# An MLP of two experts: from every token through both, batch by batch, to all tokens sorted by expert in nine pieces

## The diff under test

All four batches finish their attention first. Each batch's tokens are then written to a buffer in memory (x_rows). Early in the kernel, each token's place among all 1024 is worked out from the mask: tokens of expert v from the front, those of expert l from the back, in 9 x 128 places, so that no piece of 128 places holds both. A scatter of token numbers to these places gives the list rows_of. For each of the nine pieces (UNITS) an indirect DMA gathers its 128 rows, which are normed, transposed and multiplied with the weights of the piece's one expert; where these lie in w_up and w_down is read from a register. The matmuls are turned around: the 128 tokens are stationary and 345 weight columns move; the hidden features are therefore transposed (six of 115) before the down matmuls. An indirect DMA scatters the finished rows to the output. The hidden features are padded to 690 instead of 704 for each expert.

```diff
-FP = 704
-NFE = FF // P
-NF = 2 * NFE + 1
+FP = 690
+NF = 6
+FC = FP // NF
+GROUP = 4
+UNITS = GROUP * S // P + 1
...
-        one("square3", ACTE, 0.9, "cdense.out")
-        one("rstd3", POOL, 1.0, "square3")
-        one("norm3", DVE, 0.8, "rstd3")
-        one("miT", PE, 0.44, "norm3", take=1)
-        one("miT.out", DVE, 1.4, "miT", ends=["miT"])
-        for i in range(NF):
-            one("hidden", PE, 1.73, "miT.out", *gone("down", 1, 1), j=i, take=1, at=LOADED["mlp"])
-            one("tanh", ACTE, 0.38, ("hidden", i), *far("silu", b * NF + i - TANHS), j=i)
-            one("silu", DVE, 0.86, ("tanh", i), j=i, ends=[("hidden", i, 0)])
-        for n in range(NT):
-            one("down", PE, 4.75, ("silu", NF - 1), j=n, take=1)
-            one("down.out", DVE, 0.42, ("down", n), j=n, ends=[("down", n, 0)])
+        one("store", SP, 0.7, "cdense.out")
+        if b % GROUP < GROUP - 1:
+            continue
+        for u in range(UNITS):
+            at_once = [("store", b - k, 0) for k in range(GROUP)] if u == 0 else []
+            one("gather", POOL, 1.2, *at_once, ("rows", -1, 0), j=u)
+            one("square3", ACTE, 0.6, ("gather", u), j=u)
+            one("rstd3", POOL, 1.0, ("square3", u), j=u)
+            one("norm3", DVE, 0.4, ("rstd3", u), j=u)
+            one("miT", PE, 0.25, ("norm3", u), j=u, take=1)
+            one("miT.out", ACTE, 0.38, ("miT", u), *([("up", 2 * (u - 4) + 1)] if u >= 4 else []), j=u, ends=[("miT", u, 0)])
+            for h in range(2):
+                k = 2 * u + h
...
-            for name, b, n in order[DVE]:
-                if name == "down.out":
-                    wait(done["down.out"], b, n + 1)
-                    sp.dma_start(t["out"][b][:, n, :], X[:, b, n, :]).then_inc(out_stored.sem, 16)
+            wait(done["ids"], 0)
+            sp.dma_start(rows_of[:], token_at.rearrange("(u p) o -> p (u o)", p=P), allow_slow_non_contiguous=True).then_inc(rows_known.sem, 16)
+
+            def store(b, _):
+                wait(done["cdense.out"], b)
+                r_ = S * (b % GROUP)
+                sp.dma_start(x_rows[b // GROUP][r_:r_ + S].rearrange("(n p) d -> p n d", p=P), X[:, b]).then_inc(sent[b].sem, 16)
...
+            def ids(_, __):
+
+                pool.wait_ge(sorting_loaded.sem, 2 * 16)
+                pool.wait_ge(rows_empty.sem, 16)
+                wait(done["rank.out"], 0)
+                for i in range(BATCH * NT):
+                    pool.indirect_dma_start(token_at, bass.IndirectOffsetOnAxis(ap=place_int[:, i:i + 1], axis=0), token_ids[:, i:i + 1], None)\
+                        .then_inc(done["ids"].sem, 16)
+
+            def gather(b, u):
+                g = b // GROUP
+                wait(done["rows"], 0)
+                for k in range(GROUP):
+                    wait(sent[GROUP * g + k], 0)
+                pool.indirect_dma_start(sorted_x(g, u), None, x_rows[g], bass.IndirectOffsetOnAxis(ap=rows_in[:, g, u:u + 1], axis=0),
+                                        bounds_check=GROUP * S - 1, oob_is_err=False).then_inc(gathered[u].sem, 16)
...
+            def scatter(b, u):
+                g = b // GROUP
+                wait(done["down.out"], g, u + 1)
+                pool.indirect_dma_start(t["out"], bass.IndirectOffsetOnAxis(ap=rows_of[:, UNITS * g + u:UNITS * g + u + 1], axis=0),
+                                        sorted_x(g, u), None, bounds_check=BATCH * S - 1, oob_is_err=False).then_inc(out_stored.sem, 16)
...
+            def silu(b, k):
+                g, (u, h) = b // GROUP, divmod(k, 2)
+                no = g * 2 * UNITS + k
+                gate, up = (bank(i)[:, 0:3 * FC] for i in place["up", b, k])
+                part = hidden(g, u)[:, 3 * FC * h:3 * FC * h + 3 * FC]
+                wait(done["tanh"], 0, no + 1)
+                if k >= 4:
+                    wait(done["hT"], g, k - 3)
+                dve.scalar_tensor_tensor(part, tanh[:, no % TANHS, :], 1.0, gate, ALU.add, ALU.mult).then_inc(half_silu.sem, 1)
                 wait(half_silu, 0, no + 1)
-                dve.tensor_tensor(H[:, i, :], H[:, i, :], psum[:, S:2 * S], ALU.mult).then_inc(done["silu"].sem, 1)
...
+                dve.tensor_tensor(part, part, up, ALU.mult).then_inc(done["silu"].sem, 1)
...
+            def expert_of(g, u):
+
+                if (g, u) not in whose_:
+                    wait(done["rank.out"], 0)
+                    k = UNITS * g + u
+                    whose_[g, u] = pe.value_load(whose_int[0:1, k:k + 1], min_val=0, max_val=1)
+                return whose_[g, u]
+
+            def miT(b, u):
+                g = b // GROUP
+                wait(done["norm3"], g, u + 1)
+                out = claim(place["miT", b, u][0], done["miT.out"], g, u + 1)
+                for c in range(DC):
+                    last = nc.tensor.transpose(out[:, P * c:P * c + P], sorted_normed(g, u)[:, P * c:P * c + P], ident)
+                last.then_inc(done["miT"].sem, 1)
+
+            def up(b, k):
+                g, (u, h) = b // GROUP, divmod(k, 2)
                 pe.wait_ge(up_loaded.sem, 2 * 16)
-                wait(done["miT.out"], b)
-                out = claim(place["hidden", b, i][0], done["silu"], b, i + 1)
-                for k in range(2):
+                wait(done["miT.out"], g, u + 1)
+                e = expert_of(g, u)
+                out = [claim(i, done["silu"], g, k + 1) for i in place["up", b, k]]
+                for part in range(2):
                     for c in range(DC):
...
+                        at = e * (2 * FP) + (FP * part + 3 * FC * h)
+                        last = mm(out[part][:, 0:3 * FC], sorted_T(g, u)[:, c, :], w_up[:, c, bass.ds(at, 3 * FC)], c == 0, c == DC - 1)
+                last.then_inc(done["up"].sem, 1)
+
+            def turned_hidden(b, k):
+                g, (u, h) = b // GROUP, divmod(k, 2)
+                wait(done["silu"], g, k + 1)
+                out = claim(place["hT", b, k][0], done[f"hT.out{h}"], g, u + 1)
+                for i in range(3):
+                    at = FC * (3 * h + i)
+                    last = nc.tensor.transpose(out[0:FC, P * i:P * i + P], hidden(g, u)[:, at:at + FC], ident)
+                last.then_inc(done["hT"].sem, 1)
+
+            def down(b, u):
+                g = b // GROUP
+                pe.wait_ge(down_loaded.sem, 16)
+                for h in range(2):
+                    wait(done[f"hT.out{h}"], g, u + 1)
+                e = expert_of(g, u)
+                out = claim(place["down", b, u][0], done["down.out"], g, u + 1)
                 for i in range(NF):
-                    last = mm(out[:, 0:D], H[:, i, P * n:P * n + P], w_down[:, i, :], i == 0, i == NF - 1)
+                    last = mm(out[:, 0:D], hidden_T(g, u)[0:FC, i, :], w_down[0:FC, bass.ds(e * (NF * D) + D * i, D)], i == 0, i == NF - 1)
                 last.then_inc(done["down"].sem, 1)
```

More of the change, by code:

```diff
@@ L62, in constants, with sorting @@
     return out
[L69 to L72, removed]
+def sorting():
+    out = np.zeros((P, R_ALL), np.float32)
+    i, tile = np.arange(P), np.arange(BATCH * NT)
+    out[:, R_LT:R_LT + P] = i[:, None] < i[None, :]
+    out[:, R_ONE:R_ONE + P] = 1.0
+    out[:, R_END:R_END + 8] = P * UNITS - 1 - (P * (tile % (GROUP * NT))[None, :] + i[:, None])
+    out[:, R_GROUP:R_GROUP + 8] = P * UNITS * (tile // (GROUP * NT))[None, :]
+    out[:, R_UNIT:R_ALL] = P * np.arange(UNITS)[None, :]
+    return out
+PE, ACTE, DVE, POOL, SP = "pe", "act", "dve", "pool", "sp"
+LAG = {PE: 0.2, ACTE: 0.1, DVE: 0.1, POOL: 0.15, SP: 2.0}
+LANDS = {"gather": 2.5, "ids": 9.0}
+START = (0.0, 45.7, 52.5, 115.3)
+PULL = 0.001
+EXPS = ("p2s", "p2c")
 LOADED = {"in": (5.0, 11.0, 13.0, 20.0), "gate": 9.0, "qkv": 18.0, "late": 24.0, "mlp": 36.0}
@@ L81, in add @@
         last = None
-        if j > 0:
+        if j > 0 and (name, b, j - 1) in work:
             last = (name, b, j - 1)
@@ L90, in add @@
                                 slot=slot, ends=list(ends), at=at)
+    add("experts", -1, 0, DVE, 0.3, at=30.0)
+    add("rank", -1, 0, PE, 0.6, [("experts", -1, 0)], take=1, at=30.0)
+    add("rank.out", -1, 0, DVE, 1.5, [("rank", -1, 0)], ends=[("rank", -1, 0, 0)], at=30.0)
+    add("ids", -1, 0, POOL, 12.0, [("rank.out", -1, 0)], at=30.0)
+    add("rows", -1, 0, DVE, 0.15, [("ids", -1, 0)])
     add("masks", -1, 0, DVE, 3.5, at=18.0)
@@ L151, in plan @@
             if u % 2 == 0:
-                one("p2s", PE, 1.2, "nms.out", j=u // 2, quad=True)
+                one("p2s", PE, 1.2, "nms.out", "v.out", j=u // 2, quad=True)
             one("exps", ACTE, 1.05, ("p2s", u // 2), j=u, slot=True, ends=[("p2s", u // 2, u % 2 * 2), ("p2s", u // 2, u % 2 * 2 + 1)])
@@ L227, in order_of_work @@
             continue
-        tail[key] = work[key]["us"] + LAG[work[key]["engine"]] + max([tail[f] for f in followers[key] if f[1] == key[1]], default=0.0)
```

(135 more changed lines are left out.)

119 lines of the change are left out of this document (82 added, 37 removed).

## The computation

```python
def expert_mask(tt):
    vm = jnp.zeros(tt.shape, dtype=bool)
    vm = vm.at[:, :-1].set((tt[:, :-1] == 1) & (tt[:, 1:] == 1))
    return vm
...
    vm = expert_mask(token_type_ids)[..., None]
...
    hidden_states = hidden_states + cctx @ cdense_w
    mi = rms_norm(hidden_states, ln_post_attn_w)
    v_out = jax.nn.silu(mi @ v_gate) * (mi @ v_up) @ v_down     # (4, 256, 256) @ (256, 688), (688, 256)
    l_out = jax.nn.silu(mi @ l_gate) * (mi @ l_up) @ l_down
    hidden_states = hidden_states + jnp.where(vm, v_out, l_out)
    return hidden_states
```

## The kernel as it stood

| | |
|---|---|
| median of 3 runs | 374.31 us (372.67 to 374.81) |
| the profiled execution: its time, its span | 372.3 us, 370.6 us |
| TensorE matmul busy | 346.9 us (94%) |
| VectorE busy | 186.5 us (50%) |
| ScalarE busy | 123.8 us (33%) |
| GpSimd busy | 47.8 us (13%) |
| chain of work that ended last, share of TensorE | 83% |
| mean granted clock of TensorE | 0.991 |

### Profiler output for the unedited kernel

How to read it: one execution, slowest core, us unless ns; L and a number is a source line. 1 busy time by engine, 2 the same in 40 slices (tenths; PEclk the granted TensorE clock), 3 DMA queues, 4 the chain that set the end, 5 groups by cost and what they waited for, 6 DMA issues and landing times.

```text
span 370.6 us, 6464 instructions
## 1 busy us (share of the span) xinstructions
PE 346.9 (94%) x2724; PEld 244.6 (66%) x2724; DVE 186.5 (50%) x347; ACT 123.8 (33%) x257; POOL 47.8 (13%) x77
## 2 busy tenths in 40 slices
PE   4799999999998699999799999999999999999987
PEld 3576665666675365657476558668876776868865
DVE  0687746615747932255955672035568422442430
ACT  1334230344355146605133333482320064110210
POOL 4011331151033032110000000230100000000000
PEclk9999999999999879999999999999999999999999
DMA  7997000000000000000000000000000000000000
GB/s 235 409 408 298 2 0 2 0 2 2 0 2 3 2 0 2 2 2 1 2 0 3 0 2 16 16 2 2 0 1 2 18 12 2 0 2 28 1 2 28
DMA packets 5789, 13.96 MB, mean 38 GB/s; under 512 B 640, under 2 KB 3200, under 8 KB 5504
## 3 DMA queue, kind: packets, MB, share of 16 engines
q1 hardware_dynamic: 4608, 12.32, 8.6%
q10 hardware_dynamic: 1152, 1.22, 1.0%
HBM read 12.49 MB, written 1.05 MB: 37 GB/s over the span
## 4 chain that ended last, share of the span: by engine, by line
PE 83%; DVE 5%; ACT 4%; DMA 4%; SPq 1%; issue 1%; POOL 0%; DVEq 0%; POOLq 0%
PE wide L844 78%; DMA H<-in_mask 4%; PE wide L875 3%; PE wide L1040 2%; SPq L429 1%; ACT probs L596 1%; DVE mx L770 1%; ACT squares L551 1%; ACT near L611 1%; DVE mx L765 1%; DVE H L822 1%; DVE H L824 1%; DVE X L815 1%; PE wide L991 0%; ACT tanh L637 0%
## 5 line engine op out<-in xcount | busy, mean ns | idle before, releaser
L844 PE MATMUL wide<-TVL,w_up 128*128 128x256 f32 (+1 forms) x384 | 83.0, 384 | 1.5 <-DVE TVL L743 1.5
L844 PEld LDWEIGHTS wide<-TVL,w_up 128*128 128x128 f32 (+1 forms) x384 | 63.1, 181 | 18.2 <-issue 9.3
L596 ACT ACTIVATE probs<-wide 128x1024 f32<-128x1024 f32 x56 | 54.3, 1024 | 31.1 <-PE wide L844 31.1
L770 DVE TENSOR_REDUCE mx<-wide 128x4 f32<-128x1024 f32 x32 | 38.2, 1218 | 14.7 <-PE wide L844 14.7
L844 PE MATMUL wide<-qkv,TVL 128*128 128x512 f32 (+1 forms) x128 | 43.4, 487 | 0.0
L844 PE MATMUL wide<-home,near 32*128 32x256 f32 (+2 forms) x528 | 41.0, 384 | 2.4 <-ACT home L582 0.8
L637 ACT ACTIVATE tanh<-wide 128x256 f32<-128x256 f32 x44 | 16.9, 383 | 76.1 <-PE wide L844 76.1
L844 PE MATMUL wide<-w_down,H 128*128 128x256 f32 x176 | 39.5, 382 | 2.2 <-DVE H L824 2.2
L822 DVE SCALAR_TENSOR_TENSOR H<-tanh,wide 128x256 f32<-128x256 f32 x44 | 18.4, 419 | 43.7 <-ACT tanh L637 43.5
L844 PEld LDWEIGHTS wide<-w_down,H 128*128 128x128 f32 x176 | 32.9, 190 | 9.1 <-issue 4.8
L765 DVE TENSOR_REDUCE mx<-wide 128x4 f32<-128x1024 f32 (+1 forms) x24 | 28.5, 1220 | 16.7 <-PE wide L844 16.6
(11 more groups left out here) (102 smaller groups left out, 349.7 us busy)
## 6 DMA issues: line engine op xcount, KB each, us to landing
w_up<-in_up SPq DMA_DIRECT2D x2, 1408.0 KB, 14.3
near<-in_near SPq DMA_DIRECT2D x4, 384.0 KB, 9.9
qkv<-in_qkv SPq DMA_DIRECT2D x2, 768.0 KB, 12.6
X<-in_x SPq DMA_DIRECT2D x4, 256.0 KB, 13.2
out<-X SPq DMA_DIRECT2D x8, 128.0 KB, 1.7
w_down<-in_down SPq DMA_DIRECT2D x1, 768.0 KB, 16.3
w_down<-in_down SPq DMA_DIRECT2D x1, 640.0 KB, 18.5
memT<-in_memT ACTq DMA_DIRECT2D x4, 128.0 KB, 9.8
```

The source lines that it names most:

```text
L596: act.activation(probs[slot][:], wide[place[scores, b, u // 2][u % 2 * 2] // 2][:], ACT.Exp).then_inc(done[name].sem, 1)
L770: dve.tensor_reduce(mx[:, b, n, 2 * hf:2 * hf + 2, 2 * ip:2 * ip + 2], wide[place["p1c", b, u // 2][u % 2 * 2] // 2][:].rearrange("p (j h ...
L844: return nc.tensor.matmul(out, lhsT, rhs, start=start, stop=stop, skip_group_check=True, **kw)
```

## Forecast, written ahead of the run

TensorE, busy 346.9 of 370.6 us, was taken as the bound, by MLP matmul columns. Attention to 258, hand-over 10, pieces 46 to 81 and scatter 5 gave a span of 319 to 354; middle plus 3: 339 us, range 312 to 362.

## On the chip

The kernel now needs 0.95% more time.

After the change the kernel takes 377.44 us (median of 7, 374.66 to 378.0), before it 372.68 us (median of 7 on the same chip): ratio 1.0095, 95% interval 1.0057 to 1.0133. It became about 1% slower, where 339 us were forecast. (For the run with the sorting's loads moved ahead, further down, the ratio leaves out the five slowest of ten executions, counted as slow, while its median keeps them.)

What follows compares the result with a forecast made beforehand.

Steps and rivals of the forecast that it cites:

- a hand-over of 10: Between attention and first piece: store, indirect transfers, norm and transpose with TensorE idle, estimated at 10 us.
- nine pieces in 46 to 81: The sorted MLP after the attention: 46 us if register-addressed matmuls run like fixed ones, 81 us if they cost twice.
- a last scatter of 5: At the kernel's end: the last scatter of finished rows to the output adds 5 us.
- the price without a cost of register addresses: In the nine pieces: 46 us, if matmuls addressed by register run like fixed ones.
- about 15 us of new gaps, so the attention ends at 258 us: In the attention without MLP filling: the last batch's score reductions and exponentials stand alone, 15 us of gaps, end 258 us.
- the 243 us that the prediction put for no new gap: End of the last attention without its earlier MLP work, if no gap opened: 324 - 81 = 243 us.
- some 46 us of TensorE work replace 123: In the MLP: up matmuls 23 us, down 12 and new transposes 11, some 46 us, replace 123 us.
- The doubt whether register addresses double a matmul's cost: In the pieces' matmuls: addressing by register might cost twice as much, 81 us instead of 46, which no row priced.
- The way to slower that the prediction named: Attention gaps reach 20 us, register addressing more than doubles matmuls, pieces run serially, 99 us: 377 us; slower given 0.09.

## Review

### Why the prediction was wrong

The prediction was 339 us, clearly faster; 377.4 us were measured against 372.7 us, 1% slower. It added four stretches: attention to 258 us, a hand-over of 10, nine pieces in 46 to 81, a last scatter of 5. The trace after has 279.9, 10.2, 77.8 (290.1 to 367.9) and 5.0 us. The middle of the sum was a span of 336.5 us and 372.9 us were measured; of these 36 us, 22 lie in the attention and 14 in the pieces (32, if the pieces are held against 46 us, the price without a cost of register addresses, which was the case that held).

**The main cause of the measured outcome** is that the MLP's old place was worth as much as its saved work. With the MLP of before moved unsorted behind the attention, and nothing else changed, the span rose from 370.6 to 405.0 us: +34.4. The rest of the change, above all the sorting, brings it down to 372.9 us: -32.1. The two cancel. By the times it is the same: 372.7 us before (median), 406.7 with the MLP moved (one execution), 377.4 after (median), so +34.0 and -29.3. Either mistake of the prediction by itself would still have left the kernel faster: its sum is 359 us with 83 us for the pieces, and 344 us with the attention ending at 280 us and the pieces at 46 us (estimates from the sum's own terms).

The same in another count: the kernel before with its MLP left out altogether has a span of 278.8 us. What an MLP adds to that is its price:

| kernel (profiled execution) | span, us | added to 278.8 | TensorE time of the MLP, us |
|---|---|---|---|
| before | 370.6 | 91.8 | 124.9 |
| five of the eleven hidden parts left out, MLP in its old place | 337.6 | 58.8 | 71.7 |
| MLP of before, moved behind the attention | 405.0 | 126.2 | 120.4 |
| after the change | 372.9 | 94.1 | 83.4 |

(TensorE time: up and down matmuls and 2.4 us of transposes, an estimate at 0.15 us each; after the change 83.4 with all its transposes.) Before, a quarter of the MLP's TensorE time, 33 us, was free. Of these, 20 us are waits that it filled: TensorE idles 43.9 us without an MLP and 23.7 us with it. The other 13 us are that the attention's own matmuls hold TensorE 222 us beside the MLP and 234.9 us without it. After the change none of it is free, and the hand-over and the tail come on top.

**The step "about 15 us of new gaps, so the attention ends at 258 us" failed.** It ends at 279.9 us, 37 us above the 243 us that the prediction put for no new gap. By the traces 241 us would have done (222 us of attention matmuls and 18.8 us of idle time, as before), and two things make up the 39 us above that.

- Idle time up to that point grew by 24.4 us (43.2 against 18.8). Most of it is waits for VectorE's maxima and ScalarE's exponentials: 21.7 us in all against 3.5 before, and not only in the last batch, as the prediction had it, but from 100 us on.
- The attention's matmuls held TensorE some 14 us longer (236.7 us against 346.9 - 124.9 = 222). A part of that is the clock. TensorE was busy 6.4 of the 10 us from 120 us on; then, between 132.6 and 156.5 us, it had the lower level, 1.2 GHz, for 20.5 us. In all it worked 19.3 us at that level up to the end of the attention, against 6.5 us before. Eight rows of one shape took 2.09 us there and 1.14 us at the full level, so the clock accounts for some 6 of the 14 us (an estimate: of the 12.8 us more at the lower level, a little under half); where the other 8 us come from is not shown. From 190 to 260 us TensorE was busy 60.8 of 70 us and the clock stayed at 2.4 GHz, so not every stretch with waits lowered it.

The Trainium skill, "TensorE: Matmul & The Clock Gate", section "What's actually happening", says that an array that has idled runs at 1.2 GHz until activity lets it back to 2.4 GHz. The hand-over agrees: TensorE idled 8.7 us, the granted clock was 0.50, and the first 16 rows of up matmuls took 0.40 us each, against 0.29 later.

Hardly any of this comes from the sorting. The kernel before with its MLP left out, which sorts nothing, ends its last attention step at 276.2 us, 3.7 us earlier, with 234.9 us of TensorE work; with its MLP moved behind the attention its last attention matmul ends at 274.3 us (279.1 after the change).

**The step "some 46 us of TensorE work replace 123" failed by a count.** The prediction set 72 new up matmuls against 384 old ones, and 54 new down matmuls against 176. The 384 and 176 were rows of the trace, two for each fp32 matmul; the 72 and 54 were matmuls of the program, one each. The new up and down matmuls have 144 and 108 rows and hold TensorE 46.2 + 25.0 us; with 12.2 us of transposes, 83.4 us. The saving is 41.5 us, not 77. The Trainium skill, "FP8 and Floating Point Precision", section "TensorE Precision Notes", gives true fp32 four passes through the array; two rows of 0.216 us for 256 columns (eight took 1.73 us before), two column times each at 2.4 GHz, agree.

**The doubt whether register addresses double a matmul's cost was unfounded.** The sum used 81 us for that case, and the pieces did take 78: the upper price came out by luck, because the miscount, too, was by a factor of two. Eight rows of 345 columns take 2.32 us in the chain after, 0.84 ns a column in each row; before, eight rows of 256 took 1.73 us, 0.84 ns too. What registers may cost is seen only ahead of the first pieces, 1.15 and 0.9 us of "issue" in the chain (L1030 is the helper through which the up and down matmuls pass):

```profile
288.94 1.15 issue
290.09 6.38 PE wide L1030 x16
296.49 0.46 ACT tanh L761
297.22 0.90 issue
298.12 2.58 PE wide L1030 x8
300.92 2.32 PE wide L1030 x8
```

**The hand-over (10 us) and the tail (5 us) were right.** The kernel before with its MLP moved behind the attention shows what the hand-over replaces: it needed 4 us from the last attention matmul to its first up matmul, and in the kernel before, the tail after the last down matmul was 2.6 us.

**The way to slower that the prediction named** (pieces of 11 us each, gaps of 20) was not the one taken: pieces took 8.6 us, and the attention ended 37 us above the 243. Its sum, 377 us, is close to what was measured by luck: 21 us too much for the pieces and 17 us too little for the attention.

With the four loads of the sorting moved ahead, so that TensorE no longer waits 3.5 us for them at 33 us, the kernel took 374.1 us (median of ten), 3.3 us less than 377.4; the kernel before, measured beside it, took 373.1 us. So these loads account for a part of the loss, and whether the kernel without that wait is faster or slower than the one before is not shown.

Not tried: sorted pieces of two batches at a time, which would keep some filling, and an order of the attention's steps planned for running without the MLP, which might leave fewer waits.

### What to carry to other kernels

Work that fills another stage's waits costs less than its own duration; before it is moved or gathered at the end, price it by a run without it (here 92 us for 125 us of TensorE work), and add to the plan the waits that it leaves open, and the time at the lower clock that may come with them. Count old and new work in one unit: rows of the trace on both sides, or program instructions on both, never one against the other. And where saved work and lost overlap are of one size, small terms count: here the wait for a few small loads at the end of a long queue was worth, by the medians, some 3 of the 4.8 us by which the kernel ended up slower.

### What the runs showed that was not expected

- One fp32 matmul leaves two rows in the trace, a transpose one (72 transposes, 72 rows).
- Matmuls whose moving operand has a register address ran at 0.84 ns a column in each row, like those with fixed ones.
- After the idle hand-over, 16 up rows took 6.36 us, 0.40 us each, against 0.29 later: the mean granted clock was 0.50 in the 10.2 us of the hand-over.
- A gather of 128 rows of 1 KB held GpSimd 1.0 to 1.3 us and landed after 2.8 us (median); a scatter of them held it about 1.0 us and landed after 2.4 us. TensorE waited for the first gather alone (in the hand-over); the last scatter makes the tail.
